# Issuing the last sequence's token-shift copies in the attention block instead of the feed-forward block

### Which function is being tuned?

```python
def shift_tokens(t):
    a, s = jnp.split(t, 2, -1)
    s = jnp.pad(s, ((0, 0), (1, 0), (0, 0)))[:, :-1]
    return jnp.concatenate([a, s], -1)
...
def ffn_layer(x, g, bln, W1, b1, W2, b2):
    mu = x.mean(-1, keepdims=True)
    var = ((x - mu) ** 2).mean(-1, keepdims=True)
    xn = (x - mu) / jnp.sqrt(var + 1e-05) * g + bln
    hg = xn @ W1 + b1
    a, gate = jnp.split(hg, 2, -1)
    return a * jax.nn.gelu(gate, approximate=False) @ W2 + b2
```

### Which lines change?

The three copies of sequence 7 are issued at the end of SyncE's part of the attention block, after the same wait for `x_added`. As before, SyncE doesn't wait for their landing; DVE does, ahead of its statistics of sequence 7. In the feed-forward block SyncE now starts with `load_attention`.

```diff
                     def before_feed_forward(b):
                         sp.wait_ge(S["x_added"], count(b, 3) + 1)
-                        shift_tokens(sp, xsA[:, b], XA, b, "xa_loaded", shifted(b))
+                        shift_tokens(sp, xsA[:, b], XA, b, "xa_loaded", shifted(b) if b + 1 < B else None)
 
                     before_attention(2, 0)
                     for b in range(4):
                         before_attention(b + 3, (b + 1) % 2)
                         before_feed_forward(b)
                     before_attention(7, 1)
-                    for b in range(4, B - 1):
+                    for b in range(4, B):
                         before_feed_forward(b)
...
             with nc.Block() as block:
                 @block.sync
                 def _(sp):
-                    sp.wait_ge(S["x_added"], count(B - 1, 3) + 1)
-                    shift_tokens(sp, xsA[:, B - 1], XA, B - 1, "xa_loaded", None)
                     load_attention(sp, l + 1)
                     for b in range(2):
                         sp.wait_ge(S["f_added"], seq(b) + 1)
```

### What did one profiled run look like?

One profiled execution on the slowest core, in us unless ns is written; L12 is line 12 of the kernel. 1 busy time (PEld: TensorE's weight loads), 2 busy tenths in 40 slices (PEclk: granted clock), 3 DMA queues, 4 the chain that ended last, 5 costly groups with the idle time before them and its releaser, 6 DMA issues. The chain is left out here.

```text
span 5969.5 us, 158414 instructions
## 1 busy us (share of the span) xinstructions
PE 4841.4 (81%) x66767; PEld 2887.7 (48%) x66776; DVE 4288.4 (72%) x6410; ACT 2310.5 (39%) x3178; POOL 3103.2 (52%) x1871
## 2 busy tenths in 40 slices
PE   4889779988998899889988998899846866852567
PEld 2556445554555455545554555455534644631345
DVE  4455379977997799779977997799752665524995
ACT  1444335534553455345534553455310423210242
POOL 3730057745774577457745774577423225764111
PEclk9999889999999999999999999999965977775676
DMA  3000000000000000000000000000034221233000
GB/s 114 1 4 2 22 14 10 9 24 12 10 9 24 11 11 9 24 11 11 9 24 11 11 8 25 11 11 8 25 105 185 65 53 49 64 96 69 1 1 15
DMA packets 225350, 175.65 MB, mean 29 GB/s; under 512 B 128012, under 2 KB 196638, under 8 KB 223006
## 3 DMA queue, kind: packets, MB, share of 16 engines
q1 hardware_dynamic: 198526, 127.81, 7.4%
q0 software_dynamic: 25856, 34.30, 2.3%
q10 hardware_dynamic: 288, 3.34, 0.2%
HBM read 103.01 MB, written 50.96 MB: 26 GB/s over the span
## 5 line engine op out<-in xcount | busy, mean ns | idle before, releaser
L1231 POOL TENSOR_TENSOR Lrn<-Lss,Lmhalf 128x16 f32<-128x16 f32 x384 | 1119.3, 2915 | 591.5 <-DVE Lss L1147 591.5
L987 PE MATMUL LpsT<-Luw,LxsT 128*32 128x512 f32 x6144 | 824.2, 606 | 60.0 <-issue 36.2
L1237 POOL TENSOR_TENSOR Lra<-Lra,Lrn 128x1024 f32<-128x1024 f32 x384 | 730.5, 1902 | 45.5 <-POOL Lrn L1231 30.4
L1078 ACT ACTIVATE LU<-LpsT 128x512 f32<-128x512 f32 x768 | 456.9, 595 | 551.5 <-PE LpsT L987 551.4
L1143 DVE TENSOR_REDUCE Lss<-Lsq 128x16 f32<-128x1024 f32 x384 | 466.5, 1215 | 176.8 <-ACT Lsq L1074 174.3
L1249 POOL TENSOR_TENSOR Lpr<-Lpr,Lrden 128x1024 f32<-128x1024 f32 x192 | 365.2, 1902 | 289.2 <-DVE Lrden L1209 289.2
L1165 DVE TENSOR_TENSOR Lra<-Lra,Lrb 128x1024 f32<-128x1024 f32 x384 | 468.9, 1221 | 6.5
L975 PE MATMUL LpsK<-Lwqk,LxsT 128*128 128x512 f32 x768 | 397.2, 641 | 47.2 <-ACT LkT L1095 34.7
L1008 PE MATMUL LpsU<-LkT,LqT 64*32 64x64 f32 x24576 | 427.1, 220 | 0.0
L1020 PEld LDWEIGHTS LpsO<-LU,LPT 128*32 128x32 f32 x12288 | 348.3, 111 | 149.6 <-issue 119.0
L975 PE MATMUL LpsQ<-Lwqk,LxsT 128*128 128x512 f32 x768 | 390.3, 632 | 36.2 <-ACT LqT L1083 15.5
(11 more groups left out here) (595 smaller groups left out, 9852.3 us busy)
## 6 DMA issues: line engine op xcount, KB each, us to landing
Rtoep<-Kernels SPq DMA_DIRECT2D x32, 1024.0 KB, 10.2
Lwqk<-L_ffn_Wqkv SPq DMA_DIRECT2D x7, 1024.0 KB, 5.2
Lxs<-XF SPq DMA_DIRECT2D x50, 128.0 KB
Lxs<-XF SPq DMA_DIRECT2D x50, 127.0 KB
LxsA<-LXA SPq DMA_DIRECT2D x48, 128.0 KB
LxsA<-LXA SPq DMA_DIRECT2D x48, 127.0 KB
BySlot<-L_ffn_c_empty SPq DMA_DIRECT2D x1, 5152.0 KB, 33.0
Cxb<-BySlot SPq DMA_DIRECT2D x16, 322.0 KB, 3.2
```

The lines of the kernel that those rows point to most:

```text
L987: m = nc.tensor.matmul(psT[32 * q:32 * q + 32, :], xsT[:, par, j, 32 * n:32 * n + 32], uw[:, q, :, :], start=True, stop=True, tile_positio ...
L1078: nc.scalar.activation(U[:, j, n, :], psT[:], ACT.Copy).then_inc(S["u_copied"], 1)
L1231: nc.gpsimd.tensor_tensor(rn[:, 16 * s:16 * s + 16], ss[:, 16 * s:16 * s + 16], mhalf[:, 16 * s:16 * s + 16], ALU.pow).then_inc(S["rn_read ...
L1237: nc.gpsimd.tensor_tensor(A, A, bcast(rn[:, 16 * s:16 * s + 16], 2, LD), ALU.mult).then_inc(S[nrm], 1)
```

### What were the times without the change?

| | before |
|---|---|
| median of 3 runs | 5971.54 us (5971.32 to 5972.14) |
| the profiled execution: time, span | 5971.32 us, 5969.5 us |
| mean granted TensorE clock | 0.894 |
| PE busy | 4841.4 us (81%) |
| PE weight loads | 2887.7 us (48%) |
| DVE busy | 4288.4 us (72%) |
| ACT busy | 2310.5 us (39%) |
| POOL busy | 3103.2 us (52%) |

### Did it help?

Slower: a run takes 0.85% more time than it did.

| | before | after |
|---|---|---|
| median of 6 runs | 5970.29 us (5964.02 to 5972.14) | 6023.93 us (6017.01 to 6027.91) |
| span of the profiled execution | 5969.5 us | 6021.1 us |
| mean granted TensorE clock | 0.894 | 0.882 |

The ratio of after to before is 1.0085, 95% interval 1.0074 to 1.0095: slower. The interval is far from 1; the ratio goes by 15 executions after the change (median 6021.3 us) and puts the difference at some 51 us, while the two medians of the table are 53.6 us apart and the two profiled spans 51.6 us. Single executions of either kernel lie some 8 to 20 us apart.

A forecast was written before the change was run, and what follows sets the result against it. No engine's throughput was taken to bound the kernel where the change acts, but the attention to feed-forward hand-over; about 8.0 us more idle per layer, 6 x 8.05 = 48 us, nearly nothing back, gave 6020 us, range 6012 to 6028.

The forecast's parts named there:

- 7.98 us of issuing in each layer: Attention to feed-forward hand-over: SyncE's issuing of sequence 7's three shift copies becomes idle time of PE, DVE, ACT and POOL.
- 6 x 8.05 = 48 us: Six hand-overs: issuing plus the start behind the addition, less what the barrier already costs, about 8.0 us added per layer.
- the start behind the addition: Hand-over: the moved issues still can't start before DVE's last addition to XA; added to the 7.98 us, no separate size.
- the barrier behind the issuing: Hand-over: what the barrier already costs is subtracted; before, DVE's first statistics came 0.41 us after its last addition.
- Nothing came back: Feed-forward block: attention weights start 8 us earlier within it, but PE's transposes had no wait for them; nearly nothing returns.
- a longer half-clock stretch after the longer pause: PE after the hand-over: clock already 0.50 with the shorter pause; the longer one costs at most some 1 us a layer.
- the dear one: SyncE's queue at the hand-over: the third issue, of one partition, takes 6.52 us, the same in all 48.
- the issue holds SyncE's instruction stream: SyncE at the hand-over: the first weight load starts 0.23 us after the third issue ends, so that issue holds the stream.
- The rival that the prediction named for a loss of only 8 us: Hand-over: only the next copy is blocked, barrier passes after at most about 1.4 us; 6 x 1.4, 5980 us; same 0.09.

### Why was the prediction right, and where its reading missed?

**The main cause.** SyncE's issuing of sequence 7's three copies moved from behind the barrier, where the other engines worked beside it, to ahead of it, where they all wait. The issuing takes 7.97 us each time. In each of the six layers DVE's wait at the barrier grew from 0.41 us to between 8.8 and 8.9 us, together from 2.5 to 53.2 us. That is 50.7 us, and 0.85% of the time. With only SyncE's wait for the last addition moved ahead of the barrier, and the copies left behind it, the kernel took 5969.2 us against 5973.1 us of the kernel before: no loss.

**The sum.** The prediction had 7.98 us of issuing in each layer, taken from the trace of the kernel before, and 6 x 8.05 = 48 us in all. The issuing took 7.97 us. The prediction doesn't write out its 8.05 us; they come out if the start behind the addition is put at some 0.07 us and the barrier behind the issuing at its old 0.41 us. Measured were 0.03 us for the start, and from the end of SyncE's third issue to DVE's first instruction 0.88 us instead of 0.41. The same 0.88 us passed in the two kernels in which sequence 7's copies were issued in another order or split. So the barrier is the term that was mis-sized: 0.03 + 7.97 + 0.88 - 0.41 = 8.47 us more in each layer, 2.5 us more over six layers than forecast. The rest of the way from 6020 to 6024 us lies within the spread of single executions.

**Nothing came back.** The prediction said that nothing is won by the attention weights' being loaded 8 us earlier within the feed-forward block, as their first reader had no wait for them. The block's length from the first statistics to the last addition bears this out: 508.3 us for the six blocks before, 511.8 us after, not less.

**The clock.** The prediction allowed for up to 1 us a layer from a longer half-clock stretch after the longer pause. From the first statistics to the first addition to XF the six blocks took 24.0 us in the mean before and 24.6 us after. But with only SyncE's wait moved, where the pause is as short as before, they took 24.5 us, and single blocks go from 23.7 to 25.4 us in one and the same kernel. PE resumes at a granted clock of 0.50 (1.2 GHz) in either kernel. The first layer, before and then after (first PE busy, last granted clock, DMA share, GB/s):

```profile
1286.50:1292.20 5.70, 4.66 (x9) 2.12 (x10) 2.41 (x13) 2.06 (x2) 1.01 (x1) 0.50 0.24 43
1292.20:1310.00 17.80, 15.98 (x65) 8.92 (x64) 9.20 (x30) 5.61 (x9) 1.50 (x2) 1.00 0.36 122
1294.30:1301.00 6.70, 5.64 (x10) 2.56 (x11) 2.43 (x13) 2.06 (x2) 1.01 (x1) 0.50 0.54 184
1301.00:1303.00 2.00, 2.00 (x4) 0.73 (x3) 0.00 (x0) 1.03 (x2) 0.00 (x0) 0.59 0.00 0
1303.00:1310.00 7.00, 5.18 (x16) 2.37 (x15) 3.72 (x14) 1.59 (x3) 1.01 (x1) 1.00 0.00 0
```

Over the six layers the clock is back at 1.00 (2.4 GHz) 5.0 to 6.1 us after PE resumes in the kernel before, 5.0 to 8.3 us after, and 5.4 to 7.3 us with only the wait moved. So these 0.6 us a layer can't be put down to the pause; either way they are within the 1 us that the prediction allowed.

**What the reading had wrong.** The prediction called the third copy's issue, of one partition, the dear one, 6.52 us in all 48 cases, and concluded that the issue holds SyncE's instruction stream. The stream is held, but this copy is not what costs. Issued ahead of the 127-partition copy it took 0.62 us, and the long issue (5.65 us) moved to the weight load that then came next behind the slow copy; with the 127-partition copy split in 112 and 15 partitions, the one-partition copy took 0.68 us in its old place. The 6.5 us are a hold behind the 127-partition copy, which moves its 130 KB at 18 GB/s, and they fall on whatever copy SyncE issues next. The forecast of this change was right all the same, because the change moved all three copies together and kept their order, so that the hold stayed on the third of them. That much was luck: the prediction blamed the wrong copy, and this change didn't ask which. The rival that the prediction named for a loss of only 8 us, that the next copy is blocked and the semaphore instructions are not, is right on how the queue behaves: with the one-partition copy issued first and the 127-partition copy last, SyncE passed the barrier without the hold, the wait at it was 2.9 us, and the kernel took 5984.1 us against 5973.1. As an account of this change it fails because here the blocked copy itself stands ahead of the barrier.

### What carries over to other kernels?

Read a long issue in a DMA queue by what was issued before it: swap the two, or look at the transfer rate during the issue, before calling the copy itself expensive. Copies issued between the last producer and a barrier are on everybody's path, with the full length of their issuing; behind the barrier they were free here. If they must stand ahead of it, put the slow transfer last, so that the hold falls on a copy behind the barrier, or cut it into pieces that move faster, as 112 and 15 partitions did here (5992.3 us, against 5984.1 us with the slow copy last). In neither form was issuing ahead of the barrier as good as leaving the copies behind it.

### What did the runs show of the hardware that was not expected?

- A copy of 127 partitions x 4 rows of 256 bytes ran at 18 GB/s, with a busy share of 0.08 of the 16 DMA engines; 112 partitions of the same rows, shifted the same way, ran at 143 GB/s in the mean with a share of 0.68, and a 128-partition copy at over 200 GB/s in most of its slices. The 127-partition copy's own issue is short, 0.70 us.
- The Trainium skill (DMA: Bandwidth & Descriptors, Issuing engines are not separate DMA queues) says that the time to start a DMA on a sequencer is usually small beside the DMA itself. Here the issue of a 1 KB copy lasted 6.5 us, behind its slow forerunner, and the measurement decides.
- The hold ended 7.2 to 7.3 us after the slow copy's issue began, in the kernel after some 1.5 us before its last bytes moved, and it stopped the next copy but no semaphore instruction. Whether it is a full queue or another limit in the handing over of descriptors wasn't tried.
- After SyncE's last issue the barrier took 0.88 us (in three kernels, with last issues of 0.68 to 6.54 us), with SyncE last after its wait alone 0.46 us. What the issue adds stays open.
